# Expert weights cast ahead of time: 44 pieces dealt over five chunks instead of 32 over the first three

## The diff under test

- The casts go to (chunk, expert) pairs from a first expert per chunk: experts 4-7 of chunk 0, 6-7 of chunk 1, 3-7 of chunks 2 and 3, 2-7 of chunk 4. That is 22 pairs, 44 pieces; before, it was 4, 8, 4, 0 and 0 pairs, 32 pieces.
- During the projection 42 pieces are issued (30 plus 8 plus 4), the last two after the float32 loads of chunk 0.
- Those four loads wait until four x tiles of the output projection have landed.
- ScalarE issues the loads of experts 4 and 5 of chunk 0 first, and those of 6 and 7 behind the copy of the first transposed token tile.
- Experts are stored in reverse order, so that the cast ones come first in each scratch tensor; the row table `wrow` is computed accordingly, with one VectorE operation more at the start.

```diff
-CAST = [(0, e) for e in range(4, NE)] + [(1, e) for e in range(NE)] + [(2, e) for e in range(4)]
+CAST_FROM = [4, 6, 3, 3, 2]
+CAST = [(c, e) for c in range(NC) for e in range(CAST_FROM[c], NE)]
 PIECES = [(c, e, h) for c, e in CAST for h in range(2)]
...
         s.wait_ge(S("mm"), G_E)
-        for e in range(4, NE):
+
+        def load0(e):
             s.wait_ge(self.d_pc[e], 32)
-            s.dma_start(out=self.wbuf(buf(e), 0), in_=self.e_wb[0][e - 4]).then_inc(self.d_first[e], 16)
+            s.dma_start(out=self.wbuf(buf(e), 0), in_=self.e_wb[0][NE - 1 - e]).then_inc(self.d_first[e], 16)
+
+        load0(4)
+        load0(5)
         s.wait_ge(S("dif"), 1)
         s.activation(out=sm["wgt"][:, :, :], in_=sm["dif"][:, :, :], func=AF.Sigmoid).then_inc(S("wgt"), 1)
         untranspose3(0)
+        load0(6)
+        load0(7)
         untranspose3(1)
...
-            if 18 <= seq < 42:
+            if 18 <= seq:
                 piece()
-            if 18 <= seq < 34 and seq % 2 == 0:
+            if 18 <= seq < 26 or 26 <= seq < 34 and seq % 2 == 0:
                 piece()
...
             if (c, e) in CAST:
                 src = self.e_wb[c]
-                g.wait_ge(self.d_pc[e], 32 * (c + 1) if e >= 4 else 32 * c)
+                g.wait_ge(self.d_pc[e], 32 * sum((i, e) in CAST for i in range(c + 1)))
...
         g.wait_ge(S("mm"), G_O)
         g.wait_ge(S("qr"), 8)
+        for i in range(4):
+            g.wait_ge(self.d_xi[i], 16)
         for e in range(4):
             load0(e)
-        assert not left
+        while left:
+            piece()
```

More of the change, by code:

```diff
@@ L181, in declare @@
         self.yd = [nc.dram_tensor(f"yd{c}", [2 * TO, WC[c]], F32).ap() for c in range(NC)]
-        self.e_wb = [nc.dram_tensor(f"e_wb{c}", [n, 128, ND * WC[c]], BF16).ap() for c, n in enumerate((4, NE, 4))]
+        self.e_wb = [nc.dram_tensor(f"e_wb{c}", [n, 128, ND * WC[c]], BF16).ap() for c, n in enumerate(NE - a for a in CAST_FROM)]
         self.ps = [nc.alloc_psum_tensor(f"ps{i}", [128, 512], F32) for i in range(NB)]
@@ L631, in dve @@
             v.memset(sm["early"][:, e:e + 1], float(EARLY[e] + 1 if e < len(EARLY) else 0))
-        v.tensor_scalar(out=sm["wrow"][:, :], in0=sm["iota_e"][:, :], scalar1=128.0, scalar2=sm["iota_p"][:, 0:1],
+        v.tensor_scalar(out=sm["wrow"][:, :], in0=sm["iota_e"][:, :], scalar1=-128.0, scalar2=sm["iota_p"][:, 0:1],
                         op0=ALU.mult, op1=ALU.add)
+        v.drain()
+        v.tensor_scalar(out=sm["wrow"][:, :], in0=sm["wrow"][:, :], scalar1=128.0 * (NE - 1), scalar2=None,
+                        op0=ALU.add)
         v.memset(sm["eps"][:, :], LN_EPS)
@@ L986, in piece @@
             n = ND * WC[c] // 2
-            g.dma_start(out=self.e_wb[c][e - 4 * (c == 0), :, h * n:(h + 1) * n],
-                        in_=self.e_w[c][e, :, h * n:(h + 1) * n]).then_inc(self.d_pc[e], 16)
+            g.dma_start(out=self.e_wb[c][NE - 1 - e, :, h * n:(h + 1) * n],
+                        in_=self.e_w[c][NE - 1 - e, :, h * n:(h + 1) * n]).then_inc(self.d_pc[e], 16)
         for seq in range(48):
@@ L1021, in load0 @@
         def load0(e):
-            g.dma_start(out=self.wbuf(buf(e), 0), in_=self.e_w[0][e]).then_inc(self.d_w[buf(e)], 16)
+            g.dma_start(out=self.wbuf(buf(e), 0), in_=self.e_w[0][NE - 1 - e]).then_inc(self.d_w[buf(e)], 16)
         def load(c, e, late):
@@ L1245, in _lay_out @@
         g_w=np.ascontiguousarray(gate_w.T.reshape(ND, 128, NE).transpose(1, 0, 2).reshape(128, ND * NE)),
-        **{f"e_w{c}": np.stack([by_width(expert_w[e], c) for e in range(NE)]) for c in range(NC)},
+        **{f"e_w{c}": np.stack([by_width(expert_w[NE - 1 - e], c) for e in range(NE)]) for c in range(NC)},
         e_b=np.ascontiguousarray(expert_b)), table(np.cos), table(np.sin)
```

## The computation

```python
def attn(X):                       # X is layernorm(x), D = 2048
    QKV = einsum('bsd,ed->bse', X, W_in) + b_in
    Q, K, V = split(QKV, 3)
    Q, K = rope(Q, D // 2), rope(K, D // 2)
    A = sum(K / max(norm(K), 1e-12) * V, axis=-2)
    return einsum('bsd,ed->bse', A[:, None, :] * Q, W_out) + b_out + X

def ffn(x):                        # x is layernorm(x), flattened to tokens
    top_w, top_i = top_k(x @ gate_w.T, 2)
    gates = scatter(softmax(top_w), top_i)
    y = einsum('td,edo->eto', x, expert_w) + expert_b
    return einsum('te,eto->to', gates, y)

x = x + attn(layernorm(x))
x = x + ffn(layernorm(x))
```

## Baseline

| | before |
|---|---|
| time, median of 3 (lowest to highest) | 1343.14 us (1340.65 to 1350.64) |
| time of the profiled execution | 1338.49 us |
| its span on the slowest core (all cores) | 1336.9 us (1316.3 to 1336.9) |
| TensorE busy | 1133.2 us (85%) |
| chain that ended last: PE | 58% |
| chain that ended last: DMA | 27% |
| of it, `yd<-stg,dst` (scatter of outputs) | 13% |
| of it, `ring<-e_w,wid` (float32 expert load) | 6% |
| TensorE's wait for the first gathered tile (`xg<-x2d,idx`) | 15.2 us |
| DMA software queue | 150.06 MB, 64.9% of 16 engines' span |

### Its profile

One profiled execution on the slowest core, in us unless ns is written; L12 is line 12 of the kernel. 1 busy time (PEld: TensorE's weight loads), 2 busy tenths in 40 slices (PEclk: granted clock), 3 DMA queues, 4 the chain that ended last, 5 costly groups with the idle time before them and its releaser, 6 DMA issues.

```text
span 1336.9 us, 17592 instructions; the slowest of 8 cores (1316.3 to 1336.9 us)
## 1 busy us (share of the span) xinstructions
PE 1133.2 (85%) x5963; PEld 549.9 (41%) x5963; DVE 397.2 (30%) x853; ACT 306.1 (23%) x361; POOL 253.4 (19%) x300
## 2 busy tenths in 40 slices
PE   1899999999999999999489936999987876785793
PEld 1444444444444444444144424555433332332351
DVE  4466223336544444400346651110000000000022
ACT  4566335430000001222043322332110111111120
POOL 2000001001001000000000004555443234132341
PEclk9999999999999999999789977999988887888896
DMA  8954479999999999973994258997989998999866
GB/s 226 244 161 158 66 107 117 119 123 160 122 141 119 140 126 142 130 126 83 209 259 158 95 200 274 297 244 267 312 178 191 203 219 157 202 205 220 170 206 209
DMA packets 58449, 236.68 MB, mean 177 GB/s; under 512 B 11927, under 2 KB 22327, under 8 KB 49536
## 3 DMA queue, kind: packets, MB, share of 16 engines
q0 software_dynamic: 31712, 150.06, 64.9%
q1 hardware_dynamic: 26080, 78.68, 18.1%
q10 hardware_dynamic: 576, 6.82, 1.6%
HBM read 361.65 MB, written 72.35 MB: 325 GB/s over the span
## 4 chain that ended last, share of the span: by engine, by line
PE 58%; DMA 27%; DVE 4%; issue 4%; ACT 3%; DVEq 2%; POOL 1%; another core or an unknown queue 1%; SPq 0%; ACTq 0%; POOLq 0%
PE ps L274 40%; DMA yd<-stg,dst 13%; PE ps L431 10%; DMA ring<-e_w,wid 6%; PE ps L322 4%; DMA x<-x_all 3%; DMA xs<-x_all 3%; PE ptr L401 1%; PE ps L434 1%; DVE bn L762 1%; DMA xg<-x2d,idx 1%; DVEq L769 1%; POOL yd L1067 1%; POOL ring L1033 1%
## 5 line engine op out<-in xcount | busy, mean ns | idle before, releaser
L274 PE MATMUL ps<-xlnT,wr 128*128 128x512 bf16 x2560 | 559.8, 381 | 9.7 <-ACT xlnT L478 8.4
L431 PE MATMUL ps<-ring,xg 128*128 x1840 | 373.4, 360 | 76.6 <-DMA ring<-e_w,wid 40.3
L274 PEld LDWEIGHTS ps<-xlnT,wr 128*128 128x128 bf16 x2560 | 250.9, 98 | 313.7 <-issue 18.2
L431 PEld LDWEIGHTS ps<-ring,xg 128*128 128x128 bf16 x1840 | 182.9, 103 | 238.4 <-issue 130.2
L1067 POOL DMA_INDIRECT yd<-stg,dst x115 | 119.7, 1041 | 260.6 <-ACT stg L596 236.8
L596 ACT ACTIVATE stg<-ps,gs 128x416 f32<-128x416 f32 (+1 forms) x115 | 67.8, 602 | 409.0 <-DMA yd<-stg,dst 281.2
L946 DVE TENSOR_TENSOR xc<-xc,y 128x832 f32<-128x832 f32 x16 | 16.4, 1027 | 359.8 <-DMA y<-yd 359.8
L322 PE MATMUL ps<-wo,yT 128*128 128x512 bf16 x512 | 118.3, 389 | 5.6 <-DVE x L755 4.2
L701 DVE SCALAR_TENSOR_TENSOR pb<-ps,bcol,kT 128x512 bf16<-128x512 f32 x64 | 47.9, 750 | 110.6 <-PE ps L274 110.6
L322 PEld LDWEIGHTS ps<-wo,yT 128*128 128x128 bf16 x512 | 49.9, 100 | 65.5 <-issue 12.3
L486 ACT ACTIVATE kT<-ps,bcol 128x512 bf16<-128x512 f32 x64 | 43.9, 685 | 123.2 <-PE ps L274 123.2
(11 more groups left out here) (152 smaller groups left out, 591.8 us busy)
## 6 DMA issues: line engine op xcount, KB each, us to landing
e_wb<-e_w POOLq DMA_DIRECT2D x32, 832.0 KB, 33.4
xs<-x_all SPq DMA_DIRECT2D x16, 1024.0 KB, 10.7
y<-yd SPq DMA_DIRECT2D x32, 416.0 KB
wr<-w_k POOLq DMA_DIRECT2D x16, 512.0 KB, 26.6
wr<-w_v POOLq DMA_DIRECT2D x16, 512.0 KB, 10.6
wo<-w_o POOLq DMA_DIRECT2D x4, 2048.0 KB, 62.9
wr<-w_q POOLq DMA_DIRECT2D x16, 512.0 KB, 53.1
x<-x_all SPq DMA_DIRECT2D x8, 1024.0 KB, 6.4
```

What stands on the lines that cost most here:

```text
L274: mm = te.matmul(ps[:, :], self.wr[seq % NR][:, dc, :], xh[:, dc, lo:lo + CH], start=(dc == 0), stop=(dc == ND - 1))
L431: te.matmul(ps[:, 0:W], self.xg[j][:, dc * 128:(dc + 1) * 128], self.ring[:, bass.ds(v - self.RB, W * 2)].bitcast(BF16), start=(dc == 0), ...
```

## A guess before measuring

TensorE was taken to bound the run up to the expert stage, the DMA engines chunks 2 to 4 from about 813 us. Sum: 1343 - 35 (experts) - 16 (normalised tile) - 6 (gather) + 22 (Q) = 1308 us, range 1280 to 1340.

## Measured

Change in run time: +0.61%.

The kernel became slower by 0.6%: the ratio of the new times to the old is 1.0061, 95% interval 1.0035 to 1.0087, over 20 runs of each. The medians are 1356.55 us after and 1347.51 us before.

A forecast was written before the change was run, and what follows sets the result against it.

The forecast's parts named there:

- The expert stage: Expert stage: six loads turned from float32 to bf16 save at most 51 us, counted as 35 us, an estimate.
- TensorE's 40.3 us of waiting for float32 weights: Expert stage: TensorE's idle time for float32 expert weights, cited with DMA at 0.95 for DMA bounding chunks 2 to 4.
- The extra pieces in the projection: Q projection: ten added cast pieces of about 6.5 us each on the DMA engines, charged as 22 us of waiting.
- a backlog of 65 us of transfers: Projection: ten pieces' transfers, less some 5 and about 24 us free, leave 36 us queued ahead of the last w_q tiles.
- The wait for the first normalised tile of the output projection: Output projection start: holding four chunk 0 loads until x tiles land removes 16 us of TensorE's 16.8 us wait.
- The first gathered tile: First gather: two instead of four loads beside it shorten its 15.2 us wait by some 6 us.
- The way to the other side: Whole kernel: backlog stops TensorE the full 36 us, chunk 1 loses all that later chunks win; 1357 us.

## Review

### Why the prediction was wrong

The forecast was 1308 us and faster by over 1%; measured were 1356.55 us, slower by 0.6%. The main cause is the twelve additional cast pieces. They take more time from DMA engines that are already full than the six bf16 loads give back. Two kernels measured side by side on one chip and alike in everything but the casts show it: with 32 pieces dealt evenly the kernel took 1314.5 us, and with all 44, the twelve extra ones behind the last Q weights, 1356.0 us. In stages, the change against those 32 pieces: Q ends 50.9 us later (672.2 against 621.3), the output projection takes 13.1 us more (152.9 against 139.8), the expert stage 26.9 us less (462.7 against 489.6). The price is 64 us, the return 27.

- **The expert stage, predicted -35 us for six loads turned from float32 to bf16: near in size, in part by luck.** It went from 492.2 to 462.7 us, -29.5. It has three parts, as runs of the parts showed: the new load order alone makes it 13.0 us longer, the even dealing of 32 pieces 15.6 us shorter, six float32 loads fewer 27 us shorter, 4.5 us a load. The prediction had put all of it on the six loads, with 5.8 us each. It had also taken TensorE's 40.3 us of waiting for float32 weights as a sign of what those loads cost; the even dealing, with as many float32 loads as before, brought this wait to 2.6 us on the slowest core.
- **The extra pieces in the projection, predicted +22 us: this step failed.** The prediction had a backlog of 65 us of transfers less 29 us of free DMA time, 36 us, and then forgave 14 more because weights are loaded ten buffers ahead. Measured: Q, the last of the projections, ends 49.8 us later (median of the cores). Ten pieces held the engines 74 us longer (empty at 668 instead of 594 us), 7.4 us each and not 6.5, although these ten write 0.79 MB each and not 0.85 as the prediction said. The idle time after 594 us was no room for all of them: Q weights must land before their tile starts, the last of them at about 615 us (Q's end less one tile of 7 us), so 21 us were usable and not 29. The ten buffers forgave nothing, as the rise of a Q weight's landing from 53.1 to 87.0 us, past the 70 us that they cover, shows. 74 less 21 is 53, and that is what the slowest cores show (last Q matmul at 675.2 instead of 622.2 us): 43.7 us are TensorE's waits for Q weights, most of the rest slower tiles after them (granted clock 0.91 and 0.86 in the windows from 560 to 600 and 600 to 660 us, 1.00 before).
- **The wait for the first normalised tile of the output projection, predicted -16 us for holding four float32 loads back until four x tiles have landed: right in size with this step alone, and the change undoes it itself.** With the load order alone the output projection went from 155.1 to 139.2 us. That it came so close is partly luck: of the 16.8 us for the first tile, 10.0 came back as a wait for the fourth, and another wait that went (4.2 us) and a higher granted clock (0.96 against 0.91 over the stage) made up for it. In the full change the stage takes 152.9 us. Here too a step of the prediction failed: it had counted only the ten pieces in the projection and given the last two, behind the float32 loads of chunk 0, no price. In the two kernels that have just these two pieces there, one with the long and one with the short Q stage, the output projection takes 152.9 and 155.5 us, in the two that have none 139.2 and 139.8. They hold up the stores of the second x tile, whose buffer the sixth needs: from the store to that load it is 56.9 and 58.1 us with the two pieces, 42.8 and 43.6 without. In the full change TensorE then stands still for 22.8 us in one piece.
- **The first gathered tile, predicted -6 us for two instead of four loads beside the first gather: right.** The stretch from the last output projection matmul to the first expert tile went from 35.7 to 27.9 us, and stayed at 27 to 28 us in every kernel with the new order.
- **The way to the other side was named with 1357 us, and that the measured 1356.55 us came out there is luck.** It let the backlog of the pieces stop TensorE for 36 us; Q ended 49.8 us later. It let float32 loads of chunk 1 eat all that the later chunks win; chunk 0 became 36.2 us longer (129.0 against 92.8), but the rest of the expert stage 65.7 us shorter (333.7 against 399.4). And it kept the 16 us of the output projection, of which 2.2 were left.

A rival is ruled out too: that the pieces cost only because they stand ahead of the Q weights in one queue. With the twelve extra pieces moved behind the last Q weight, Q ended at 620.9 us, undisturbed, and the kernel still took 1356.0 us, since the output projection grew to 212.9 us.

What stays open: what holds the transfers to some 130 GB/s from 560 to 660 us while the engines' share is full, where the kernel before had 158 from 560 to 590 us: memory, conversion, the engines themselves or the mix of transfers. No run here takes these apart. Nor did any run put the extra pieces where the engines had room. The kernel before has such a stretch, the second half of the output projection, with a DMA share of 0.34:

```profile
700.00:777.00 77.00, 71.50 (x452) 35.29 (x450) 47.18 (x144) 29.13 (x23) 0.00 (x0) 1.00 0.34 123
```

The kernel with the order alone has too wide an interval to give its total gain closely (0.9687 to 1.0026); only its stages are sharp.

### What to carry to other kernels

Work that is moved ahead "into the shadow" needs idle time on the engine that does it, not on the engine that waits for it: before casting weights early, add up the bytes of the cast and compare them with the bytes that the later load saves (here 10 MB more read and 9.4 MB more written in all), and look in the trace for a stretch with a low DMA share to hold it, with the deadline of what is queued behind. Changes that come as one can be of opposite sign: the order and the even dealing of 32 pieces took the kernel to 1314.5 us, and the twelve extra pieces, in the same diff, brought it back to 1356.55 us, above where it began (1347.51 us). And price every item that moves, the two left over at the end too.

### What the runs showed of the hardware

Two pieces of 768 KB, issued on GpSimd's queue, lengthened by 13 to 16 us a stage whose inputs come through SyncE's queue: the time from the store of one x tile to the load of the next into its buffer went from 42.8 and 43.6 us to 56.9 and 58.1. A transfer's delay is thus not set by its own queue alone. TensorE's stops cost more than their length: of the ten Q tiles that started after a stop of 1.7 to 14.6 us, five took 8.4 to 9.0 us and five 7.07, and the granted clock from 600 to 660 us was 0.86 on average, between the two levels of 1.2 and 2.4 GHz, where it was 1.00 in the same stage before.
